# A decoder on eight cores: a written order for two passes, score maxima subtracted on VectorE, layer weights loaded in three parts

## The diff under test

The matmul `shift` leaves TensorE's stream. VectorE has a `shift` of its own, which adds the negated maxima to the scores and writes the result to SBUF, into the tiles `up` and `vp` that the rotation uses; ScalarE takes the exponential from there. The tile of the maxima becomes plain float32. New waits guard the shared tiles: a `shift` waits for all eight rotations of its pass, and the first two `scale` of the next pass wait for the exponentials. The score banks are free for the next scores after `shift`, and no longer after the exponential. The streams of TensorE, VectorE, ScalarE and GpSimd are written out as one loop over two passes (`e` even), so that the two passes of a layer have orders of their own. The weights of a layer come in three parts (queries and keys; values and outputs; feed-forward), each of two DMAs, with a semaphore and its own waits for each part.

```diff
-        negmax = sb("negmax", [P, 2, WINDOWS], F32R)
+        negmax = sb("negmax", [P, 2, WINDOWS])
...
+        def less_max(u):
+            return (up, vp)[u // 2][:, u % 2].rearrange("p t n -> p (t n)")
...
-                sp.dma_start(raw[:], w_layers[layer]).then_inc(w_in, 16)
...
+            def load_columns(layer, a, b, arrived):
+                half = (a + b) // 2
+                for cols in (slice(a, half), slice(half, b)):
+                    sp.dma_start(raw[:, cols], w_layers[layer, :, cols]).then_inc(arrived, 16)
+            def load_query_weights(layer):
                 sp.wait_ge(lo_made, 2 * layer)
+                load_columns(layer, W_QK[0], W_QK[1], qk_in)
+            def load_value_weights(layer):
+                sp.wait_ge(vo_sum, 2 * layer)
+                load_columns(layer, W_V[0], W_O[1], vo_in)
+            def load_ffn_weights(layer):
                 sp.wait_ge(tables_set, 2 * layer)
                 sp.wait_ge(b1_sum, layer)
                 sp.wait_ge(b1_set, layer)
+                load_columns(layer, W_1[0], W_VEC[1], ffn_in)
...
-                nc.scalar.activation(prob[:, u % 2, :], p_score[:, u % 2, :], ACT.Exp, scale=QK_SCALE).then_inc(exped, 1)
+                nc.scalar.activation(prob[:, u % 2, :], less_max(u), ACT.Exp, scale=QK_SCALE).then_inc(exped, 1)
...
+                # VectorE, scale(n, m)
+                if n and m < 2:
+                    dve.wait_ge(exped, QUADS * (n - 1) + 3 + m)
...
+            def shift(it, u):
+                k = QUADS * it + u
+                dve.wait_ge(maxed, k + 1)
+                dve.wait_ge(rotated, PROJ * (it + 1))
+                nc.vector.tensor_tensor(out=less_max(u).rearrange("p (c k) -> p c k", k=KEYS),
+                                        in0=p_score[:, u % 2, :].rearrange("p (c k) -> p c k", k=KEYS),
+                                        in1=negmax[:, u % 2, :].unsqueeze(2).broadcast_to([P, WINDOWS, KEYS]),
+                                        op=ALU.add).then_inc(shifted, 1)
...
+                # TensorE, scores(it, j)
                 if j >= 2:
-                    pe.wait_ge(exped, QUADS * it + j - 1)
+                    pe.wait_ge(shifted, QUADS * it + j - 1)
...
-            def shift(it, u):
-
-                pe.wait_ge(maxed, QUADS * it + u + 1)
-                nc.tensor.matmul(p_score[:, u % 2, :].rearrange("p (c k) -> p c k", k=KEYS), ident_r[:],
-                                 negmax[:, u % 2, :].unsqueeze(2).broadcast_to([P, WINDOWS, KEYS]),
-                                 start=False, stop=True, skip_group_check=True).then_inc(shifted, 1)
...
+            # TensorE, the first pass of the period ("if" lines left out)
+            for e in range(0, ITEMS, 2):
+                    scores(e + 1, 0)
+                    sum_squares(e + 1, 4)
+                    sum_squares(e + 1, 5)
+                attend(e, 0)
+                    sum_squares(e + 1, 6)
+                attend(e, 1)
+                    sum_squares(e + 1, 7)
+                attend(e, 2)
+                    turn_windows(e + 1, 2)
+                attend(e, 3)
+                    scores(e + 1, 1)
+                    multiply_next_weights(layer_of(e + 1) + 1, 1)
+                average(e)
+                    scores(e + 1, 2)
+                find_variance(e)
+                    scores(e + 1, 3)
+                    turn_probs(e + 1, 0)
+                    turn_probs(e + 1, 1)
+                hidden(e, 0)
+                hidden(e, 1)
+                hidden(e, 2)
+                    sum_next_bias(layer_of(e + 1) + 1)
+                    turn_probs(e + 1, 2)
+                    turn_probs(e + 1, 3)
+                feed_out(e)
+                    mix(e + 1, 0)
+                    turn_windows(e + 2, 0)
+                    project(e + 2, 0)
+                    project(e + 2, 1)
+                    mix(e + 1, 1)
...
+            # VectorE, around the maxima of the first pass ("if" lines left out)
+                copy_mix(e, 7)
+                    scale(e + 1, 6)
+                    scale(e + 1, 7)
+                    lay(e + 1, 4)
+                    highest(e + 1, 0)
+                    shift(e + 1, 0)
+                    lay(e + 1, 5)
+                    lay(e + 1, 6)
+                    denominators(e + 1, 0)
+                    lay(e + 1, 7)
+                add_attended(e)
+                    highest(e + 1, 1)
+                    shift(e + 1, 1)
+                centre(e)
+                add_residual(e)
+                    denominators(e + 1, 1)
+                    highest(e + 1, 2)
+                    shift(e + 1, 2)
+                norm(e)
+                    highest(e + 1, 3)
+                    shift(e + 1, 3)
+                    denominators(e + 1, 2)
+                    denominators(e + 1, 3)
...
```

More of the change, by code:

```diff
@@ L1212, in _ @@
             add_halves(1, 4)
-            split_next_weights(1, 0)
+            rotate(1, 4)
             add_halves(1, 5)
-            rotate(1, 4)
-            add_halves(1, 6)
+            make_next_tables(1, 0)
             rotate(1, 5)
[L1218 to L1247, removed]
@@ new lines, in _ @@
+            for e in range(0, ITEMS, 2):
+                if prepares_ffn(e + 1):
+                    make_next_tables(layer_of(e + 1) + 1, 1)
+                if e + 1 < ITEMS:
+                    add_halves(e + 1, 6)
+                    add_halves(e + 1, 7)
+                    rotate(e + 1, 6)
+                    rotate(e + 1, 7)
+                    normalise(e + 1, 0)
+                if prepares(e):
+                    split_next_weights(layer_of(e) + 1, 0)
+                if e + 1 < ITEMS:
+                    normalise(e + 1, 1)
+                if prepares(e):
+                    split_next_weights(layer_of(e) + 1, 1)
+                if e + 1 < ITEMS:
+                    normalise(e + 1, 2)
+                    normalise(e + 1, 3)
+                if e + 2 < ITEMS:
+                    add_halves(e + 2, 0)
+                    add_halves(e + 2, 1)
+                    rotate(e + 2, 0)
+                    rotate(e + 2, 1)
+                    add_halves(e + 2, 2)
+                    add_halves(e + 2, 3)
+                    rotate(e + 2, 2)
+                    rotate(e + 2, 3)
+                    add_halves(e + 2, 4)
+                    add_halves(e + 2, 5)
+                    rotate(e + 2, 4)
+                    rotate(e + 2, 5)
+                    add_halves(e + 2, 6)
+                    add_halves(e + 2, 7)
+                    rotate(e + 2, 6)
+                    rotate(e + 2, 7)
+                    normalise(e + 2, 0)
+                    normalise(e + 2, 1)
+                    normalise(e + 2, 2)
+                    normalise(e + 2, 3)
+                if e + 3 < ITEMS:
+                    add_halves(e + 3, 0)
+                    add_halves(e + 3, 1)
+                    rotate(e + 3, 0)
+                    add_halves(e + 3, 2)
+                    rotate(e + 3, 1)
+                    rotate(e + 3, 2)
+                    add_halves(e + 3, 3)
+                    rotate(e + 3, 3)
+                    rotate(e + 3, 4)
+                    add_halves(e + 3, 4)
+                    add_halves(e + 3, 5)
+                if prepares_ffn(e + 3):
+                    make_next_tables(layer_of(e + 3) + 1, 0)
+                if e + 3 < ITEMS:
+                    rotate(e + 3, 5)
@@ L1368, in _ @@
             take_last_normed()
+            square(0, 2)
             copy_windows(0, 0)
-            square(0, 2)
+            square(0, 3)
             invert_norms(0, 0)
-            square(0, 3)
+            take_last_roots()
+            square(0, 4)
+            invert_norms(0, 1)
+            square(0, 5)
+            pair_queries(0, 0)
+            take_last_tokens()
+            square(0, 6)
+            invert_norms(0, 2)
+            square(0, 7)
+            pair_queries(0, 1)
             copy_windows(0, 1)
-            square(0, 4)
+            invert_norms(0, 3)
@@ L1408, in _ @@
-            copy_mix(0, 2)
+            copy_mix(0, 4)
             invert_norms(1, 1)
+            copy_mix(0, 6)
             square(1, 6)
[L1411 to L1441, removed]
-                    nc.scalar.preload_act_table_set(GELU)
[L1443 to L1448, removed]
-                    nc.scalar.preload_act_table_set(LOG_EXP)
[L1450 to L1487, removed]
@@ new lines, in _ @@
+            for e in range(0, ITEMS, 2):
+                if e + 1 < ITEMS:
+                    pair_queries(e + 1, 1)
+                    square(e + 1, 7)
+                    invert_norms(e + 1, 2)
+                if prepares(e):
+                    take_next_products(layer_of(e) + 1, 0)
+                    round_next_weights(layer_of(e) + 1)
+                if e + 1 < ITEMS:
+                    invert_norms(e + 1, 3)
+                    exponentials(e + 1, 0)
+                    pair_queries(e + 1, 2)
+                    copy_windows(e + 1, 2)
```

(233 more changed lines are left out.)

512 lines of the change are left out of this document (233 added, 279 removed).

## What the kernel has to compute

```python
# x (16, 256, 128); two attention blocks come first, then six of these layers
for i in range(DEPTH):                                    # DEPTH = 6
    x = attn_layer(shift_tokens(x), Wqkv[i], q_scale[i], k_scale[i], Wo[i]) + x
    x = ffn_layer(shift_tokens(x), ln_g[i], ln_b[i], W1[i], b1[i], W2[i], b2[i]) + x

def attn_layer(x, Wqkv, qs, ksc, Wo):                     # 16 heads of 64
    q, k, v = heads(x @ Wqkv)
    q = l2norm(q) * qs; k = l2norm(k) * ksc
    q, k = rotate(q), rotate(k)                           # rotary, with scale
    # windows of 32 queries, each sees its own 32 keys and the 32 before
    sim = einsum('bhwie,bhwje->bhwij', bq, bk2) * 8.0     # masked
    attn = softmax(sim, -1)
    return merge(einsum('bhwij,bhwje->bhwie', attn, bv2)) @ Wo

def ffn_layer(x, g, bln, W1, b1, W2, b2):
    a, gate = split(layernorm(x, g, bln) @ W1 + b1)
    return a * gelu(gate) @ W2 + b2
```

## The kernel as it stood

| | |
|---|---|
| median of 3 runs | 636.75 us (636.24 to 636.99) |
| the profiled execution | 636.04 us |
| its span, slowest core | 634.3 us (cores 625.3 to 634.3) |
| granted TensorE clock of that core | 0.975 |
| TensorE matmul busy | 585.4 us, 92% |
| VectorE busy | 448.9 us, 71% |
| ScalarE busy | 371.9 us, 59% |
| GpSimd busy | 329.7 us, 52% |

### One profiled run, no edit

How to read it: one execution, slowest core, us unless ns; L and a number is a source line. 1 busy time by engine, 2 the same in 40 slices (tenths; PEclk the granted TensorE clock), 3 DMA queues, 4 the chain that set the end, 5 groups by cost and what they waited for, 6 DMA issues and landing times. The chain is left out here.

```text
span 634.3 us, 14049 instructions; the slowest of 8 cores (625.3 to 634.3 us)
## 1 busy us (share of the span) xinstructions
PE 585.4 (92%) x5182; PEld 453.4 (71%) x5182; DVE 448.9 (71%) x904; ACT 371.9 (59%) x730; POOL 329.7 (52%) x314
## 2 busy tenths in 40 slices
PE   7999998976999999999999899999999999999785
PEld 6666675764777877878778687787877878777663
DVE  4778746559876877769777687686976769778512
ACT  3777757544755747666485473766747666484602
POOL 2630000037885744797457675488744797456200
PEclk9999999997999999999999799999999999999967
DMA  8300000043121152311703105322062311304000
GB/s 200 105 1 1 2 2 0 2 171 103 50 84 35 28 170 109 97 40 34 238 38 101 30 13 141 152 70 66 23 179 104 89 48 34 101 4 127 5 1 17
DMA packets 33059, 44.62 MB, mean 70 GB/s; under 512 B 5344, under 2 KB 31968, under 8 KB 32224
## 3 DMA queue, kind: packets, MB, share of 16 engines
q1 hardware_dynamic: 19168, 31.13, 17.1%
q10 hardware_dynamic: 13824, 12.59, 6.0%
HBM read 18.27 MB, written 0.26 MB: 29 GB/s over the span
## 5 line engine op out<-in xcount | busy, mean ns | idle before, releaser
L1164 POOL TENSOR_TENSOR f_sqs<-f_sq 128x256 f32<-128x256 f32 x96 | 78.6, 823 | 150.8 <-ACT f_sq L1288 149.5
L1174 POOL TENSOR_TENSOR f_rot<-f_up,f_vp 128x512 f32<-128x512 f32 x96 | 130.3, 1367 | 19.2 <-DVE f_laid_k L1521 18.8
L1882 PE MATMUL f_plast<-t_y_t,t_w_vo 128*128 128x256 f32 x384 | 93.1, 388 | 0.8 <-ACT t_y_t L1336 0.8
L1181 POOL TENSOR_TENSOR f_prob<-f_prob,f_rden 128x512 f32<-128x512 f32 x48 | 52.5, 1096 | 71.6 <-DVE f_rden L1543 71.2
L1510 DVE TENSOR_TENSOR f_up<-f_pqk,t_straight 128x512 f32<-128x512 f32 x96 | 65.6, 684 | 27.2 <-ACT f_sq L1288 14.5
L1882 PEld LDWEIGHTS f_plast<-t_y_t,t_w_vo 128*128 128x128 f32 x384 | 74.6, 195 | 12.3 <-ACT t_y_t L1336 1.7
L1288 ACT ACTIVATE f_sq<-f_pqk 128x512 f32<-128x512 f32 x96 | 57.1, 596 | 38.9 <-PE f_pqk L1741 35.0
L1511 DVE TENSOR_TENSOR f_vp<-f_pqk,t_crossed 128x512 f32<-128x512 f32 x96 | 65.1, 678 | 0.0
L1739 PE MATMUL f_pqk<-f_xs_hi,t_wqk_hi 128*128 128x256 f32 x192 | 63.8, 332 | 1.2 <-DVE f_vp L1511 1.2
L1783 PE MATMUL f_plast<-f_sqs,t_head_ones 128*128 128x256 f32 x192 | 57.6, 390 | 2.9 <-POOL f_sqs L1164 2.9
L1322 ACT ACTIVATE f_prob<-f_pscore 128x512 f32<-128x512 f32 x48 | 28.8, 600 | 50.7 <-PE f_pscore L1835 50.4
(11 more groups left out here) (199 smaller groups left out, 1235.3 us busy)
## 6 DMA issues: line engine op xcount, KB each, us to landing
t_raw<-w_layers SPq DMA_DIRECT2D x6, 2632.0 KB, 10.2
t_k_pairs<-f_laid_k SPq DMA_DIRECT2D x192, 64.0 KB, 2.1
t_q_pairs<-f_laid_q ACTq DMA_DIRECT2D x96, 128.0 KB, 2.2
a_w<-w_attn SPq DMA_DIRECT2D x1, 576.0 KB, 4.6
t_trig<-consts SPq DMA_DIRECT2D x1, 512.0 KB, 5.8
a_x<-x SPq DMA_DIRECT2D x2, 128.0 KB, 3.3
out<-stream SPq DMA_DIRECT2D x1, 256.0 KB, 2.4
a_w<-w_attn SPq DMA_DIRECT2D x1, 196.0 KB, 3.6
```

What stands on the lines that cost most here:

```text
L1164: nc.gpsimd.tensor_tensor(out=sqs[:, m % 2], in0=sq[:, m % 2, 0], in1=sq[:, m % 2, 1], op=ALU.add)\
L1174: nc.gpsimd.tensor_tensor(out=rot[:, k % 3], in0=up[:, m % 2], in1=vp[:, m % 2, ::-1, :], op=ALU.add).then_inc(rotated, 1)
L1882: last = nc.tensor.matmul(p_att, w_vo[:, layer_of(it) % 2, head, :], y_t[:, head, :], start=(head == 0), stop=(head == HEADS - 1))
```

## Measured

Run time went up by 7.0%.

The kernel with the change takes 682.68 us (median of 4 runs, 679.70 to 684.88), the kernel before, measured beside it, 636.87 us. The ratio is 1.0703 (95% interval 1.0662 to 1.0744): 7% slower, 45.8 us. The profiled cores span 668.8 to 682.8 us, with a mean granted TensorE clock of 0.955 to 0.976; before they were 625.3 to 634.3 us and 0.975 to 0.989.

What follows compares the result with a forecast made beforehand. The prediction took TensorE to bound the layer stage: 636.75 us, less 14.9 for matmuls and 5.4 for waits, plus 2 given back by the longer chain, made about 618 us, range 606 to 632.

Steps and rivals of the forecast that it cites:

- 14.9 us for 48 matmuls taken off TensorE: Subtraction of the maxima on TensorE: each matmul holds the engine for 0.31 us, so removing 48 saves 14.9 us.
- 5.4 us for their waits: TensorE's idle time for the maxima, ahead of the subtraction matmuls: 5.4 us, claimed to go with the matmul.
- 2 us given back: VectorE's subtraction, about 684 ns between scores and exponential, lengthens TensorE's wait ahead of the transposes: 2 us lost.
- TensorE is the limit, so work off TensorE is time: Layer stage: TensorE, busy 38.46 and 37.22 us of 39 us stretches, bounds it; shortening its stream or idle time shortens passes.
- The rival that the prediction named: TensorE waits 0.87 us before each of 48 transpose groups, 34 us net of 8.2 already paid: about 650 us; slower, chance 0.12.
- VectorE's load: Four subtractions add 2.7 us a pass, to about 33 us of some 37.5; VectorE does not become the limit.
- The weight loads: Three loads of a layer's weights: worth nothing, as no wait on a weight load stood among the waits read.

## Afterwards

### Why the prediction was wrong

The forecast was 618 us, from 636.75: 14.9 us for 48 matmuls taken off TensorE, 5.4 us for their waits, 2 us given back. Measured were 682.68 us, 45.8 us slower than the 636.87 us measured beside it.

**The main cause.** Of these 45.8 us, 24.6 come from one decision of the new order on GpSimd (26 when each kernel is taken against the kernel before beside it): the next layer's rotary tables are made ahead of the last half sums of a pass, which TensorE needs for the norms of queries and keys, and of its last rotations. With nothing but those calls moved behind the pass's last normalisation, where GpSimd idles, the kernel took 658.04 us. In the order of the change TensorE waited 17.8 us for the half sums, five times for some 3 us; with the tables moved, 2.7 us, never for more than 0.5. With the long waits mostly came a lower clock: it fell in 28 of the 32 passes in which tables are made (four on each of eight cores, behind the start), and in one of 32 with the tables moved. One such pass of 48.8 us at a mean granted clock of 0.93 lasts 45.8 us on a core whose clock stayed up, and 42.5 us with the tables moved.

**The step that failed first: the order was not priced.** The prediction gave the new order no term in its sum and priced only TensorE and the length of one chain. It used no row of GpSimd, 52% busy before. The full diff showed `make_next_tables` go from behind the normalisations to places ahead of `rotate(5)` and `add_halves(6)`, and the trace of the kernel before showed GpSimd idle for 3.23 us right behind the tables: they lay in slack, and left it.

**"TensorE is the limit, so work off TensorE is time": this term brought nothing.** The 14.9 us of matmuls and the 5.4 us of waits for the maxima did leave TensorE. With the subtraction alone moved, in the old order, the kernel took 654.35 us, and 656.86 us where it shared no tile with the rotation: 16 and 18 us slower than the kernel before beside them. In the second, TensorE's busy time in two passes at the full clock fell from 75.1 to 73.6 us, but the passes lasted 79.2 us against 77.4. The freed time came back as idle time ahead of the transposes of the probabilities, 25.6 and 29.5 us in all against 8.2 us, about as much as was taken away. What these kernels lost on top lay in part in a longer start and a lower clock: over the cores 0.952 to 0.976 and 0.958 to 0.973, against 0.975 to 0.989.

**"2 us given back by the longer chain": much too small.** In these two kernels the wait ahead of the transposes grew by 17 and 21 us. VectorE's subtraction lasts 0.69 us, where the matmul held TensorE for 0.31 us, and stands in a stream with other work before the exponential can start. TensorE did not hide that: it came to the transposes and found the probabilities unfinished. The rival that the prediction named, a wait of 0.87 us at each of 48 groups of transposes, 650 us, comes near the time that the subtraction alone takes, but not by its sum: there were 28 waits, of up to 1.8 us, and 17 to 21 us more of them instead of 34. It is not what happened in the changed kernel, where this wait fell to 3.5 us and others, ahead of the half sums, the projections and the hidden layer, came up.

**VectorE's load: nearly right.** Some 33 us a pass were forecast; two passes show 33.06 and 35.81 us. The excess is in operations with two inputs in SBUF that were stretched beside GpSimd: the layer norm's last product, 1.37 us in the mean against 0.43 before, and `lay`, the scaling of rotated queries and keys, 0.95 us against 0.82.

**The weight loads: right.** With the three loads alone the kernel took 638.77 us, a ratio of 1.0018 with 1 inside its interval.

**What stays open.** With the tables moved, 19.5 us remain over the kernel before beside it. They lie again in the second pass of each pair, 42.5 us against 38.5, also in the last one, in which nothing is prepared for a next layer (41.7 to 42.0 against 37.6 to 37.9 us). TensorE's longest waits there are ahead of the projections, 10.1 and 7.0 us, and of the hidden layer, 6.6 us. The subtraction alone, in the old order, costs nearly as much in all, but in other waits, and at the full clock only 0.7 to 1.8 us a pair of passes instead of 4.0. How much of the 19.5 us is the subtraction and how much the rest of the new order was not separated: the new order with the subtraction on TensorE was not tried, nor was the earlier release of the score banks by itself. A wait of VectorE for the last rotation, 4.6 us long and the longest in its list, is not the cause: with it taken away the kernel took 679.5 us, though VectorE then stood still beside GpSimd instead.

### What to carry to other kernels

Work taken off the busiest engine brought nothing here, as what that engine needed next came later: ask which chain feeds the instruction behind the one removed, and price the link that replaces it. When a diff rewrites orders, look at every engine, those with idle time as well: filler work that lay in a gap cost nothing there, and 3.0 us at a time, and mostly the clock as well, ahead of a result that the limiting engine waited for. And the longest wait in the list of an engine that does not limit need not be the cause: taken away, it brought 3 us at most.

### What the runs showed of the hardware

VectorE and GpSimd hold each other up on SBUF. VectorE's `norm`, the layer norm's last product (two inputs in SBUF, 128x256), took 2.50 us where it began with GpSimd's split of the weights (core 0 of the change), and 0.42 us else. `lay` (two inputs in SBUF, 128x512) took 0.68 to 0.69 us with nothing of GpSimd beside it and up to 1.82 us beside rotations and half sums in the change; 2.17 and 2.85 us beside the splits, where these were moved next to it; and 4.37 us beside two half sums and two rotations in a row, 3.8 us together, where VectorE's wait for the rotations was taken away. GpSimd's rotations took 1.26 to 1.30 us without a `lay` beside them and up to 1.80 us with one (core 0 of the change). A subtraction, which reads PSUM and a small SBUF tile, took 0.65 to 0.69 us wherever it stood.

```profile
296.90 2.50 DVE L1677 TENSOR_TENSOR t_y_t<-t_y_t 128x256 f32<-128x256 f32 x1
```

```profile
296.75 2.37 POOL L206 TENSOR_TENSOR t_wqk_lo<-t_raw,t_wqk_hi 128x1024 fp32r<-128x1024 f32 x1
```

The Trainium skill, in "SBUF — State Buffer", section "Who interferes with whom", says that a VectorE instruction with two SBUF inputs contends with a GpSimd instruction that reads SBUF, as its second input comes through an interface that both share, and calls this contention an exclusive lock. These traces agree: 2.50 us beside a split of 2.37 us.

TensorE's clock fell to the lower of its two levels, 1.2 GHz, at single waits of 3.0 us in the change (granted share 0.50 from 368.45 to 375.20 us, core 0); eight matmuls then took 3.62 us instead of 1.89. Not each such wait did it: behind 2.97 us on core 4 the share stayed at 1.00. The same engine, with nearly as many but shorter waits (none over 1.8 us in the loop) in the run with the tables moved, kept 2.4 GHz through nearly the whole loop on all cores. In the kernel with the subtraction alone falls came behind shorter waits too: 1.83 us ahead of the transposes at 246.32, then a share of 0.51 from 247.80 to 251.20 us (core 1). Here a long wait cost more than its own length: 3.0 us of idle time and another 3.0 us of clock in one stretch.
